# One GpSimd add per group of states, two TensorE sums of y, x loaded in three pairs, and new slots

## The edit

GpSimd makes only the first of its two adds for a group, 742 elements wide. TensorE adds both remaining halves to y, with two matmuls through the identity in the place of one. The x loads, two pairs for batches 0-1 and 2-7, become three pairs for batches 0-1, 2-3 and 4-7. All tables of slots get new values; those of experts and attention for the last two batches are left out here.

```diff
-        FIRST_X = 2
-        x_loaded, x_padded = [sem(f"x_loaded{k}") for k in range(2)], sem("x_padded")
+        X_LOADS = (slice(0, 2), slice(2, 4), slice(4, B))
+        x_loaded, x_padded = [sem(f"x_loaded{k}") for k in range(3)], sem("x_padded")
...
-        pairs_added = signal("pairs_added", 2 * NG)
+        pairs_added = signal("pairs_added", NG)
...
-        DRIVE_AT = (18, 1, 2, 6, 7, 9, 16, 17)
-        PAIRS_AT = (4, 5, 7, 11, 16, 26, 30, 34)
-        SUM_AT = (13, 18, 18, 26, 28, 32, 36, 40)
+        DRIVE_AT = (26, 0, 3, 6, 10, 11, 18, 22)
+        PAIRS_AT = (4, 4, 10, 12, 16, 28, 29, 29)
+        SUM_AT = (14, 18, 22, 29, 30, 32, 35, 40)
-        PAIRS_END_AT = (5, 5, 9, 12, 14, 20, 37, 37)
-        SUM_END_AT = (11, 19, 21, 25, 26, 33, 34, 36)
-        GATED_END_AT = (22, 33)
-        FRONT_AT = dict(mean=3, center=3, square=0, var=5, rs=1, norm=3, xi0=8, xi1=8, silu=8, z0=11, z1=11, silu1=8,
-                        silu_z=7, bc=12, bc_copy=10, dt0=14, abs0=14, dt1=22, abs1=19, soft=19, dtu=16)
-        EXPERTS_AT = dict(out=11, h1=10, mean=13, square=11, var=15, rs=12, norm=14, gate=21, top=15, exp=16, pair=18,
-                          wcol=23, weigh=21, mix=23, up0=(24, 24, 28, 29), gelu0=(24, 24, 24, 24), down0=27, add0=28,
-                          up1=(26, 30, 28, 30), gelu1=(24, 24, 22, 25), down1=30, add1=31)
-        ATTENTION_AT = dict(mean3=3, square3=0, var3=5, rs3=1, norm3=2, q=7, q_copy=3, k=8, k_copy=4, v=11, v_copy=8,
-                            low=11, lowest=9, score=(12, 14, 17), top=(10, 12, 14), exp=(9, 12, 15), scale=15,
-                            diag=15, turn=(23, 23, 23), turned=(15, 17, 18), attn=24, add=20, mean4=24, square4=22,
-                            var4=27, rs4=28, norm4=29, router=31, top4=30, exp4=29, prob4=30, gates=31, gates_copy=30)
-        CHOICE_AT = (11, 17, 22, 26, 23, 27, 27, 27, 27, 24, 31, 31, 31)
-        PARTS8_AT = (11, 16, 16, 16, 17, 18, 20, 20, 31, 31, 31, 30, 30, 30)
-        PARTS9_AT = (2, 2, 5, 6, 8, 9, 10, 12, 14, 14, 16, 17, 17, 19, 20, 20, 23, 25, 8, 29)
-        SECOND_CHOICE_AT = (2, 2, 3, 4, 5, 5, 6, 11, 16, 18, 19, 9, 20)
+        PAIRS_END_AT = (8, 8, 10, 16, 17, 32, 32, 41)
+        SUM_END_AT = (13, 16, 18, 26, 31, 31, 33, 35)
+        GATED_END_AT = (26, 33)
+        FRONT_AT = dict(mean=2, center=3, square=0, var=5, rs=1, norm=3, xi0=10, xi1=10, silu=9, z0=12, z1=12,
+                        silu1=9, silu_z=9, bc=12, bc_copy=10, dt0=15, abs0=12, dt1=18, abs1=19, soft=20, dtu=20)
+        EXPERTS_AT = dict(out=11, h1=10, mean=13, square=11, var=16, rs=12, norm=14, gate=18, top=16, exp=17, pair=18,
+                          wcol=23, weigh=21, mix=23, up0=(29, 29, 30, 30), gelu0=(24, 24, 24, 24), down0=30, add0=28,
+                          up1=(30, 30, 30, 30), gelu1=(24, 24, 24, 24), down1=30, add1=30)
+        ATTENTION_AT = dict(mean3=1, square3=0, var3=5, rs3=1, norm3=2, q=9, q_copy=2, k=9, k_copy=7, v=11, v_copy=8,
+                            low=11, lowest=8, score=(12, 15, 17), top=(10, 13, 14), exp=(11, 12, 13), scale=15,
+                            diag=15, turn=(19, 20, 21), turned=(13, 16, 19), attn=22, add=21, mean4=26, square4=23,
+                            var4=30, rs4=26, norm4=28, router=31, top4=29, exp4=26, prob4=29, gates=31, gates_copy=30)
+        CHOICE_AT = (25, 25, 27, 27, 27, 28, 28, 28, 30, 31, 31, 31, 31)
+        PARTS8_AT = (9, 16, 17, 17, 17, 18, 18, 20, 30, 30, 30, 30, 31, 31)
+        PARTS9_AT = (0, 1, 4, 6, 8, 9, 15, 15, 15, 15, 17, 17, 17, 20, 25, 25, 25, 25, 26, 29)
+        SECOND_CHOICE_AT = (1, 5, 6, 8, 8, 17, 22, 22, 22, 22, 22, 22, 22)
...
-            for k, some in enumerate((slice(0, FIRST_X), slice(FIRST_X, B))):
+            for k, some in enumerate(X_LOADS):
                 sp.dma_start(x2[0:64, some, :], x_t[:, some, :]).then_inc(x_loaded[k], 16)
                 sp.dma_start(x2[64:P, some, 0:T_IN - 1], x_t[:, some, 1:T_IN]).then_inc(x_loaded[k], 16)
...
                 wait(pool, read_ready, b, 2 * g + 2)
                 r = read_of(b, g)
                 pool.tensor_tensor(r[:, 0:2, :], r[:, 0:2, :], r[:, 2:4, :], ALU.add).then_inc(pairs_added.sem, 1)
-                wait(pool, pairs_added, b, 2 * g + 1)
-                pool.tensor_tensor(r[:, 0, :], r[:, 0, :], r[:, 1, :], ALU.add).then_inc(pairs_added.sem, 1)
 
             def slot(n, i, at, after, scan, behind, ahead):
                 if after:
...
             pe.wait_ge(x_padded, 1)
 
             for b in range(B):
-                if b in (0, FIRST_X):
-                    pe.wait_ge(x_loaded[b // FIRST_X], 32)
+                for k, some in enumerate(X_LOADS):
+                    if b == some.start:
+                        pe.wait_ge(x_loaded[k], 32)
                 y = psum[:, b, 0:T]
                 mm(y, tok_w_sb[:, 0, :], x2[:, b, 0:T], start=True, stop=False)
                 mm(y, tok_w_sb[:, 1, :], x2[:, b, 2:2 + T], start=False, stop=False)
...
                         wait(pe, f_read, b + 1, F_Z + 2)
                     mm(y_bank[:, 0:T], diag_d[:, half, :], xc[i][:, half, :], start=True, stop=False)
                     y_open[0] = True
-                wait(pe, pairs_added, b, 2 * g + 2)
-                mm(y_bank[:, 0:T], ident[:, :], read_of(b, g)[:, 0, :], start=False, stop=last)\
+                wait(pe, pairs_added, b, g + 1)
+                mm(y_bank[:, 0:T], ident[:, :], read_of(b, g)[:, 0, :], start=False, stop=False)
+                mm(y_bank[:, 0:T], ident[:, :], read_of(b, g)[:, 1, :], start=False, stop=last)\
                     .then_inc(read_summed.sem, 1)
                 if last:
                     y_open[0] = False
```

More of the change, by code:

```diff
@@ L369, in audio_tower @@
[L369 to L381, removed]
@@ new lines, in audio_tower @@
+        EXPERTS_END_AT = dict(out=6, h1=2, mean=7, square=9, var=11, rs=14, norm=13, gate=14, top=14, exp=16, pair=14,
+                              wcol=17, weigh=17, mix=18, up0=(18, 20, 20, 21), gelu0=(18, 19, 19, 20), down0=28,
+                              add0=23, up1=(22, 26, 26, 27), gelu1=(23, 25, 25, 27), down1=29, add1=28)
+        ATTENTION_END_AT = dict(mean3=2, square3=0, var3=2, rs3=7, norm3=0, q=6, q_copy=8, k=7, k_copy=8, v=11,
+                                v_copy=10, low=24, lowest=29, score=(11, 12, 14), top=(12, 12, 13), exp=(12, 14, 16),
+                                scale=14, diag=16, turn=(16, 18, 19), turned=(17, 18, 20), attn=22, add=20, mean4=24,
+                                square4=27, var4=28, rs4=29, norm4=21, router=29, top4=24, exp4=29, prob4=24,
+                                gates=31, gates_copy=31)
@@ new lines, in audio_tower @@
+        ATTENTION_LAST_AT = dict(mean3=0, square3=0, var3=3, rs3=4, norm3=2, q=5, q_copy=6, k=8, k_copy=6, v=8,
+                                 v_copy=6, low=26, lowest=12, score=(9, 11, 14), top=(7, 12, 13), exp=(10, 13, 9),
+                                 scale=14, diag=17, turn=(18, 18, 24), turned=(19, 20, 22), attn=24, add=21, mean4=24,
+                                 square4=24, var4=24, rs4=24, norm4=26, router=28, top4=26, exp4=28, prob4=27,
+                                 gates=31, gates_copy=30)
```

## The computation

```python
def _L0_tok_ref(x, W, b, gamma, beta):          # x: 8 x 375 x 64
    win = concatenate([x[:, i:i + 371, :] for i in range(5)], axis=-1)
    y = relu(einsum('btk,ok->bto', win, W) + b)
    return batch_norm(y) * gamma + beta         # over all 8 x 371 tokens

def _L0_attn_ref(x, ...):
    ...                                         # xc, z, dt, Bm, Cm from x
    def step(h, ins):                           # 256 channels, 16 states
        dA = exp(dt_t[..., None] * A)
        h = dA * h + dt_t[..., None] * B_t[:, None, :] * u_t[..., None]
        y = einsum('bds,bs->bd', h, C_t)        # sum over the 16 states
        return (h, y)
    ...
    y = ys + xc * D
    y = y * silu(z)
    return einsum('bld,od->blo', y, W_out)

h = _L0_tok_ref(x, ...)
h = h + _L0_attn_ref(_layernorm(h), ...)        # scan
h = h + _L0_ffn_ref(_layernorm(h), ...)         # 2 of 8 experts per sequence
h = h + _L1_attn_ref(_layernorm(h), kernel)     # attention
h = h + _L1_ffn_ref(_layernorm(h), ...)         # 92 tokens for each of 8 experts
```

## The kernel as it stood

| what | before |
|---|---|
| median of three runs | 739.4 us |
| profiled execution, its own time | 740.27 us |
| its span in the profile | 738.5 us |
| busy over the span: PE, DVE, ACT, POOL | 602.5, 566.5, 511.4, 477.5 us |
| busy in 50 to 120 us: PE, DVE, ACT, POOL | 42.50, 62.37, 42.11, 67.51 of 70 us |
| busy in 240 to 300 us: PE, DVE, ACT, POOL | 51.31, 53.17, 47.86, 49.34 of 60 us |
| first and last start of a scan (line 1089) | 48.1 and 500.1 us |
| idle time of the scans' engine before them: for ACT, for POOL | 33.0 us, 18.5 us (17.2 of it before the first scan) |

### One profiled run, no edit

One profiled execution on the slowest core, in us unless ns is written; L12 is line 12 of the kernel. 1 busy time (PEld: TensorE's weight loads), 2 busy tenths in 40 slices (PEclk: granted clock), 3 DMA queues, 4 the chain that ended last, 5 costly groups with the idle time before them and its releaser, 6 DMA issues. The chain is left out here.

```text
span 738.5 us, 8284 instructions
## 1 busy us (share of the span) xinstructions
PE 602.5 (82%) x2476; PEld 406.5 (55%) x2476; DVE 566.5 (77%) x959; ACT 511.4 (69%) x967; POOL 477.5 (65%) x339
## 2 busy tenths in 40 slices
PE   8858276879788888889788887768899889889997
PEld 5634033445345445545545543535667768778897
DVE  3338988799799889979979979995552564659986
ACT  2376457767878877878878865562676878777775
POOL 1059997977888888888887888644252555433333
PEclk9998569899999999999999997897999999989999
DMA  6063612710820730730640550130100000000000
GB/s 159 1 246 123 216 80 88 261 42 23 287 91 4 272 127 3 260 140 3 219 180 3 193 178 30 58 114 22 58 1 14 11 1 1 28 23 1 13 11 22
DMA packets 17612, 66.63 MB, mean 90 GB/s; under 512 B 2823, under 2 KB 6431, under 8 KB 17503
## 3 DMA queue, kind: packets, MB, share of 16 engines
q1 hardware_dynamic: 17278, 65.87, 25.7%
q10 hardware_dynamic: 288, 0.23, 0.1%
HBM read 62.38 MB, written 2.18 MB: 87 GB/s over the span
## 5 line engine op out<-in xcount | busy, mean ns | idle before, releaser
L1089 DVE TENSOR_TENSOR_SCAN psum<-psum,scan_area 128x371 f32<-128x371 f32 x256 | 223.9, 919 | 51.6 <-ACT psum L847 33.0
L707 POOL TENSOR_TENSOR scan_area<-carried,b_area 128x1484 f32<-128x1484 f32 x63 | 193.0, 3074 | 17.6 <-DVE psum L1089 17.6
L847 ACT ACTIVATE psum<-carried,neg_a 128x371 f32<-128x371 f32 x256 | 135.1, 563 | 48.2 <-DVE scan_area L1071 48.0
L716 POOL TENSOR_TENSOR scan_area<-scan_area 128x742 f32<-128x742 f32 x64 | 96.1, 1502 | 60.3 <-DVE scan_area L1071 60.3
L1071 DVE TENSOR_TENSOR scan_area<-psum,c_area 128x742 f32<-128x742 f32 x128 | 118.5, 925 | 3.1 <-PE psum L1417 0.3
L1251 DVE TENSOR_TENSOR hid_g<-hid,psum 128x742 f32<-128x742 f32 x64 | 59.3, 926 | 48.9 <-ACT hid L961 27.7
L1569 PE MATMUL psum<-x_parts,weights_hi 128*128 128x372 f32 x256 | 83.0, 359 | 7.1 <-ACT gates_hl L949 4.3
L961 ACT ACTIVATE hid<-psum,vecs 128x371 f32<-128x371 f32 x128 | 66.1, 569 | 27.4 <-PE psum L1569 26.9
L1417 PE MATMUL psum<-scan_area,ident 128*128 128x371 f32 x128 | 55.3, 529 | 14.4 <-POOL scan_area L718 14.4
L718 POOL TENSOR_TENSOR scan_area<-scan_area 128x371 f32<-128x371 f32 x64 | 62.3, 973 | 5.0
L1471 PE MATMUL psum<-xn,expert 128*128 128x371 f32 x128 | 49.9, 508 | 14.4 <-ACT hid L889 9.5
(11 more groups left out here) (227 smaller groups left out, 1246.4 us busy)
## 6 DMA issues: line engine op xcount, KB each, us to landing
b_area<-b_dram SPq DMA_DIRECT2D x32, 742.0 KB, 6.7
c_area<-c_dram SPq DMA_DIRECT2D x32, 742.0 KB, 5.2
expert<-moe SPq DMA_DIRECT2D x16, 514.5 KB, 3.8
weights_raw<-moe_w SPq DMA_DIRECT2D x4, 512.0 KB, 5.5
x_area<-xn SPq DMA_DIRECT2D x8, 185.5 KB, 2.2
out<-out_sb SPq DMA_DIRECT2D x8, 185.5 KB, 2.0
x_area<-x_t SPq DMA_DIRECT2D x1, 562.5 KB, 6.3
x_area<-x_t SPq DMA_DIRECT2D x1, 561.0 KB, 8.5
```

Of the source, the lines that this page charges most:

```text
L707: pool.tensor_tensor(drive[g % 2], dtu[i][:, half:half + 1, :].to_broadcast([P, GROUP, T]), b_rows[:, GROUP * states:GROUP * (states + 1), ...
L716: pool.tensor_tensor(r[:, 0:2, :], r[:, 0:2, :], r[:, 2:4, :], ALU.add).then_inc(pairs_added.sem, 1)
L847: act.activation(ring[u % 2][:, k, 0:T], dt[i][:, half, :], ACT.Exp, scale=neg_a[:, at:at + 1])\
L1089: ins = dve.tensor_tensor_scan(h, h, drive[u // 2 % 2][:, UNIT * (u % 2) + k, :], 0.0, ALU.mult, ALU.add)
```

## Timing with the edit

New time over old: 0.9871, so faster.

| | before | after |
|---|---|---|
| median | 738.47 us (737.19 to 740.82, 4 runs) | 730.26 us (727.77 to 732.66, 4 runs) |
| ratio to before, 95% interval | | 0.9871 [0.9837, 0.9905] |
| profiled execution, its own time | 740.27 us | 732.18 us |
| its span | 738.5 us | 730.3 us |
| busy: PE, DVE, ACT, POOL | 602.5, 566.5, 511.4, 477.5 us | 634.6, 559.3, 507.7, 415.7 us |

What follows compares the result with a forecast made beforehand. It took VectorE to set the pace through the eight state scans, with neither GpSimd nor TensorE binding. Its terms summed as 739.4 - 0.4 - 1.6 + 3 - 5 = 735.4 us, range 728 to 744.

Steps and rivals of the forecast that it cites:

- neither GpSimd nor TensorE binds: Eight state scans: VectorE sets the pace, so 62 us off GpSimd and 34 us more on TensorE count nothing while batches overlap.
- the 67.5 us: Around the first batches: GpSimd busy 67.5 of 70 us; the new order there and in two last turns returns some 5 us.
- The strongest way to the slower side: Gelu burst: TensorE serves ScalarE later, 0.53 us twice in eight batches, slots give nothing back; about 748 us, slower 0.19.
- The wait for the burst of gelus: State scans: VectorE's one long wait per batch, 4.87 us for a decay made after ScalarE's gelus, stays.
- A router exp moved ahead of the last decay: State scans: it costs about 0.6 us in each of five batches, entered in the sum as plus 3 us.
- The start: Start of kernel: TensorE's 1.64 us wait for the second pair of x loads goes, 1.6 us less.
- The path from the last read to y: Behind the last scan: one add of 973 ns less, one matmul of 529 ns more, 0.4 us less.
- The 5 us for the first turns and the tail: First batches and two last turns: new order and parts of the last layer filling gaps give back some 5 us.

## Looking back

### Why the prediction was right in its direction and wrong in most of its terms

The forecast was 735.4 us with 728 to 744; measured were 730.3 us, a ratio of 0.9871 [0.9837, 0.9905]. The main cause of the gain is the new order of issue together with a shorter GpSimd group; the order alone brings about half of it up to the last y, and the shorter group with its second matmul alone is a loss. From the first scan to the last y gated by VectorE the traces show 462.6 us before and 453.4 after. With the new slots and both adds left on GpSimd it is 457.8 us, and with one add and the second matmul in the old slots 469.9 us. As whole kernels these took 736.2 us (ratio 0.9961 [0.9921, 1.0000]) and 747.4 us (1.0109). The traces place the gain: 1.2 us before the first scan, 3.8 us in turns 0 to 2, 2.9 us in turns 3 to 6 (0.72 each), 0.9 us in turn 7, 1.7 us behind the last scan, 2.4 us up to the last attention's values; 4.6 us are given back in the last stage.

- That neither GpSimd nor TensorE binds, so that nothing counts for either while batches overlap, is the step that failed, on both sides. For GpSimd it fails in the first turns, where VectorE has little but scans to do and GpSimd was busy 67.5 of 70 us. With both adds put back into the changed kernel, turns 0, 1 and 2 grew by 0.9, 1.9 and 0.5 us, 3.4 in all. Waits of VectorE for GpSimd's drives, 0.77 and 0.91 us, are 1.7 of it; longer waits for ScalarE in turn 1 are most of the rest. The prediction named the 67.5 us but booked the stretch under the slots. Giving TensorE the same added work, as matmuls with zeros, took back only 0.4 of these 3.4 us.
- For TensorE it fails where a matmul stands ahead of one that ScalarE waits for. With the old slots the second matmul made each turn from 3 to 6 longer by 1.1 us (58.3 against 57.2), although TensorE had 8.7 us idle in 60 and 4.8 us of its busy time in a turn are matmuls with zeros. The strongest way to the slower side gave about 748 us, by sums that delay ScalarE within the burst of gelus, with slots that give nothing back. The old slots took 747.4 us, but the like number is luck: ScalarE waited for TensorE within the gelus exactly as before (0.52, 0.42 and 0.36 us a turn), and the time went outside them, in four short waits of 0.21 to 0.40 us a turn. The new slots avoid it, since turns 3 to 6 take 56.5 us with one sum or with two.
- The wait for the burst of gelus, 4.87 us a turn, was said to stay. It did: 4.83 us.
- A router exp moved ahead of the last decay was to cost 0.6 us in each of five batches, 3 us, for which no row stood. It cost nothing: the decay was ready when VectorE had finished the router's softmax, and the scan behind it did not wait. From the scan that ends the long wait to the first scan of the next turn it was 7.62 us before and is 7.66 us now. Turns 3 to 6 became 0.72 us shorter each, so this term is 5.9 us off. Of the 0.72 us, 0.30 is VectorE's idle time (6.80 to 6.50 us in turn 4) and 0.41 its busy time (50.44 to 50.03 us). The busy time fell in one instruction of one element, which reads both inputs from SBUF: it stood still until GpSimd's drive ended, 0.73 us, and since the new slots put it near the end of a GpSimd add it takes 0.19 us. All five kernels with the new middle slots have 0.16 to 0.20 us there. No run moved this instruction alone, so its share is read from the traces and not tested.
- The start was put at 1.6 us for a wait of 1.64 us for x. That wait is gone, and 1.2 us remained at the first scan; the first matmul started 0.3 us later in that execution (5.94 against 5.66 us) and was slower. The five other traced kernels with three pairs of loads reach the first scan at 46.0 to 46.7 us, the two with two pairs at 48.1, so the term is right within what executions differ by. The loads bring it without the new slots: with the old middle tables the first scan starts at 46.0 us.
- The path from the last read to y was put at 0.4 us less, from an add of 973 ns against a matmul of 529. It became 1.7 us less (10.6 to 8.9 us). In the new order the add has no part in it, as it takes 8.9 us with both adds back too; in the old order the add and the second matmul alone made it 9.5 us.
- The 5 us for the first turns and the tail had no row behind them. The first turns brought 3.8 us, turn 7 0.9 and the stretch up to the last attention's values 2.4, together 7.1. How the last two split over the tables of the tail no run shows.
- The last stage was not in the sum. It has 684 matmuls before and after, and took 143.0 us at a mean granted clock of 0.98 before, 147.6 us at 0.94 after. All of the loss lies in its first part, up to the last attention's output (31.9 to 37.0 us). With the tables of the tail alone put back, that part took 32.3 us and the stage 143.7, while no kernel with the new ones had under 34.5 us there. So in the traces here the new order of the tail costs 2.2 us or more in this part, and the rest varies with the clock from one execution to the next. In one of them, with both adds back, the remaining part was quick enough (108.8 against 111.1 us) for the stage to take 143.4 us.
- That the total came so near the forecast is in part luck: a charge of 3 us that never came and gains that were sized too small stand against 4.6 us given back that the sum did not have.

The four executions of the changed kernel differ, and their mean clocks with them: 727.8 and 728.3 us at mean clocks of 0.964 and 0.967, 732.2 and 732.7 us at 0.960 and 0.958. The traced ones are among the slower, after the change (732.2 us) and before it (740.3 of 737.2 to 740.8 us).

Of TensorE's clock the Trainium skill says, in "TensorE: Matmul & The Clock Gate", Part 1, that a monitor grants the full 2.4 GHz or half of it by how busy the engine has lately been, and that the moment of a change varies from run to run. The traces agree: at any one time they record the clock as half or full, so that a value such as 0.94 is the mean of a stretch, and with the same 684 matmuls in the last stage TensorE was busy between 127.8 and 135.5 us.

Open: in the changed kernel the clock was low from 590 to 600 us (0.53), just as TensorE waited 2.51 and 1.52 us for the exps of the last attention; with both adds back the same place had 0.83. With the old tables of the tail there is one wait of 2.63 us for those exps, and not two that close together. Why the low stretch is longer in one execution than in another, no run here shows. It is also not settled why, with both adds back, the median (736.2 us) lies 4 us above the traced execution, as only that one has a trace.

### What to carry to other kernels

An engine with idle time on average can still set the pace of a short stage: cut the trace into stages, and price a change from the stage in which its engine is nearly full. Look for small instructions of the pacing engine that last far longer than their size asks, and for what ends just when they do. Where every engine issues in order, added work on a half-idle engine isn't free; ask what stands behind it in its queue and who waits for that, and place it anew together with the change. Before a stage is said to have become worse, compare its busy time and granted clock for the same count of matmuls, and then compare several kernels that share its order, as an order can itself bring the lower clock.

### What the runs showed of the hardware

GpSimd's add takes 973 ns for 371 elements a partition and 1502 ns for 742, while VectorE's product of 742 elements takes 925 ns and a TensorE sum of 371 through the identity 472 ns at the full clock. The Trainium skill, "GPSIMD Engine Reference", section 3.1, puts a two-input add of 2048 elements on GpSimd at 1.96 times VectorE's time; at 742 elements the rows here give 1.6 times (1502 to 925 ns, an add against a product that reads PSUM). VectorE's scans and its products with C, which read PSUM, take as long whether GpSimd is loaded more or less (919 and 921 ns, 925 and 925), and GpSimd's add takes 1502 and 1503 ns. Two VectorE instructions with both inputs in SBUF are another matter. The subtraction of one element takes 0.13 us (nine times in the eight traces) when GpSimd is idle. In every other case a GpSimd instruction is running, and it ends within 0.02 us of the end of one, after 0.15 to 1.44 us. In the kernel before, a subtraction of 371 elements in the last layers takes 0.53 to 0.55 us where GpSimd is idle at its start (13 times). Where GpSimd is at work it takes 0.65 to 1.31 us (19 times), and ends 0.40 us after the GpSimd instruction.
